# Graph attention over eight cores: own edge planes for two heads, products of 66 columns, and more compares on ScalarE

## The edit

For heads 2 and 3 the edges that are not in the head's plane get a plane of their own: VectorE makes it from the two comparison planes and the adjacency in one operation (`other_edges`, XOR with the fp8 code of 1, then AND), once per round. These heads' products take both levels of one kind of feature at once and put them in separate PSUM columns, which `attention` adds at the end with a reduce. The product with the adjacency now covers heads 0 and 1 alone. For each destination tile and round there are ten products of 66 columns. The numbers of heads that ScalarE compares (`ACT_HEADS`, `FIRST_HEADS`) change from 133 head-rounds in all to 176. The parts left out of the diff declare the semaphore `others_ready` and set the count of `epi` steps for the residual to 7.

```diff
--- before.py
+++ after.py
@@ -32,6 +32,8 @@
 PART = 2
 LAST_BY_TILE = 4
 CUT = 2.0 ** -6
+EDGE_WORD = 0x38383838
+OWN_HEADS = 2
 GROUPS = ((0, 1), (1, 2), (2, 4), (4, 8))
 
 
@@ -40,12 +42,12 @@
 
 PE_ORDER = "p0 d0 d1 d2 d3 s0 s1 s2 s3 s4 p1 s5 s6 s7 p2 p3 t p4 b p5 p6 p7".split()
 ACT_ORDER = "E p0 d0 d1 d2 d3 c0 p1 c1 p2 c2 p3 e0 p4 p5 e1 h0 p6 h1 p7 q e2 h2 e3 c3 h3".split()
-DVE_ORDER = ("l0 l1 l2 t0 l3 f0 f1 l4 f2 f3 l5 l6 c0 l7 c1 c2 a f4 k0 k1 b t1 f5 g f6 t2 w0 r1 m0 m1 w1 r2 m2 x0 t3 r3 x1 x2 "
-             "w2 c3 m3 w3 k2 k3 x3 f7").split()
+DVE_ORDER = ("l0 l1 l2 t0 l3 f0 f1 l4 f2 f3 l5 l6 c0 l7 c1 c2 a n0 f4 n1 k0 k1 b t1 f5 g f6 t2 w0 r1 m0 m1 w1 r2 m2 x0 t3 r3 x1 x2 "
+             "w2 c3 m3 n2 w3 n3 k2 k3 x3 f7").split()
 ROW_HEADS = (3, 2, 1, 0)
 EARLY_ROUNDS = 4
-ACT_HEADS = (2, 2, 2, 2, 3, 2, 2, 2)
-FIRST_HEADS = (2, 2, 1, 2, 2, 2, 2, 1)
+ACT_HEADS = (3, 3, 3, 2, 3, 3, 3, 3)
+FIRST_HEADS = (2, 2, 1, 2, 2, 2, 2, 2)
 
 
 def gat_resnorm(nc, xT, x_own, adj, w_nat_in, w_t_in, att_src, att_dst, bias, out):
@@ -59,8 +61,10 @@
     V = FO + 1
     HALF = 2 * V
     SPAN = 2 * HALF
-    ALONE = HEADS * HALF
-    SUMS = ALONE + HEADS * V
+    OWN = HEADS - OWN_HEADS
+    ALONE = OWN * HALF
+    SHARED = ALONE + OWN * V
+    SUMS = SHARED + OWN_HEADS * 2 * HALF
     BANK = 512
     PER_BANK = BANK // EXT
     NH = ND // BANK
@@ -83,7 +87,7 @@
 
         feat = sb("feat", [P, NT, HEADS, SPAN], F16)
         adj8 = sb("adj8", [P, ADJ_RING, ND], F8)
-        masks = sb("masks", [P, RING, HEADS, ND], F8)
+        masks = sb("masks", [P, RING, HEADS + OWN_HEADS, ND], F8)
         hs = sb("hs", [P, NT, EXT])
         d_rows = sb("d_rows", [P, HEADS, ND])
         val = sb("val", [P, VALS, PIECE * HF])
@@ -133,12 +137,15 @@
 
 
         hs_flat = hs[:, :, :].rearrange("p t k -> p (t k)")
-        by_head = ps[:, :, 0:ALONE].rearrange("p t (h q v) -> p t h q v", h=HEADS, q=2)
-        all_edges = ps[:, :, ALONE:SUMS]
+        by_head = ps[:, :, 0:ALONE].rearrange("p t (h q v) -> p t h q v", h=OWN, q=2)
+        all_edges = ps[:, :, ALONE:SHARED]
+        own_sums = d_rows[:, :, :].rearrange("p h n -> p (h n)")[:, 0:DT * 2 * OWN_HEADS * V].rearrange(
+            "p (t o q v) -> p t o q v", t=DT, o=OWN_HEADS, q=2)
+        own_head = ps[:, :, SHARED:SUMS].rearrange("p t (c l v) -> p t c v l", c=2 * OWN_HEADS, l=2)
         y = hs_flat[:, 0:DT * HF].rearrange("p (t k) -> p t k", t=DT)
         main_rows = hs_flat[:, DT * HF:DT * (HF + HEADS * V)].rearrange("p (t k) -> p t k", t=DT)
         main = main_rows.rearrange("p t (h v) -> p t h v", h=HEADS)
-        mask_words = masks[:, :, :, :].rearrange("p r h n -> p r (h n)").bitcast(U32).rearrange("p r (h n) -> p r h n", h=HEADS)
+        mask_words = masks[:, :, :, :].rearrange("p r h n -> p r (h n)").bitcast(U32).rearrange("p r (h n) -> p r h n", h=HEADS + OWN_HEADS)
         adj_words = adj8[:, :, :].bitcast(U32).rearrange("p r (o n) -> p r o n", o=1)
         by_level = feat[:, :, :, :].rearrange("p t h (l k v) -> p t l k h v", l=2, k=2)
         by_kind = feat[:, :, :, :].rearrange("p t h (l k v) -> p l k t h v", l=2, k=2)
...
@@ -356,13 +364,19 @@
             def products(jt, t):
 
                 slot, nodes = jt % RING, slice(t * P, (t + 1) * P)
-                for h in range(HEADS):
+                for h in range(OWN):
                     for level in range(2):
                         pe.matmul(ps[:, t, h * HALF:(h + 1) * HALF], masks[:, slot, h, nodes],
                                   feat[:, jt, h, level * HALF:(level + 1) * HALF],
                                   start=jt == 0 and h == 0 and level == 0, stop=False, skip_group_check=True)
+                for h in range(OWN, HEADS):
+                    for kind in range(2):
+                        first = SHARED + (2 * (h - OWN) + kind) * HALF
+                        plane = h + kind * OWN_HEADS
+                        pe.matmul(ps[:, t, first:first + HALF], masks[:, slot, plane, nodes], by_level[:, jt, :, kind, h, :],
+                                  start=False, stop=False, skip_group_check=True)
                 for level in range(2):
-                    mm = pe.matmul(ps[:, t, ALONE:SUMS], adj8[:, jt % ADJ_RING, nodes], by_level[:, jt, level, 1, :, :],
+                    mm = pe.matmul(ps[:, t, ALONE:SHARED], adj8[:, jt % ADJ_RING, nodes], by_level[:, jt, level, 1, 0:OWN, :],
                                    start=False, stop=jt == NT - 1 and level == 1, skip_group_check=True)
                 if jt == NT - 1:
                     mm.then_inc(sums_done, 1)
@@ -499,12 +513,22 @@
                     op = comparison(i, h)
                 op.then_inc(cmp_v, 1)
 
+            def other_edges(i):
+                slot = i % RING
+                dve.wait_ge(cmp_v, i + 1)
+                if act_heads(i) > OWN:
+                    dve.wait_ge(cmp_s, by_scalar(i))
+                dve.wait_ge(adj_in[i % ADJ_RING], 16 * (i // ADJ_RING + 1))
+                dve.scalar_tensor_tensor(out=mask_words[:, slot, HEADS:HEADS + OWN_HEADS, :],
+                                         in0=mask_words[:, slot, OWN:HEADS, :], scalar=EDGE_WORD,
+                                         in1=adj_words[:, i % ADJ_RING, :, :].to_broadcast([P, OWN_HEADS, ND // 4]), op0=ALU.bitwise_xor,
+                                         op1=ALU.bitwise_and).then_inc(others_ready, 1)
+
             def keep_edges(i):
                 slot = i % RING
-                dve.wait_ge(cmp_v, i + 1)
+                dve.wait_ge(others_ready, i + 1)
                 dve.wait_ge(cmp_s, by_scalar(i))
-                dve.wait_ge(adj_in[i % ADJ_RING], 16 * (i // ADJ_RING + 1))
-                dve.tensor_tensor(mask_words[:, slot, :, :], mask_words[:, slot, :, :],
+                dve.tensor_tensor(mask_words[:, slot, 0:HEADS, :], mask_words[:, slot, 0:HEADS, :],
                                   adj_words[:, i % ADJ_RING, :, :].to_broadcast([P, HEADS, ND // 4]),
                                   ALU.bitwise_and).then_inc(masks_ready, 1)
 
@@ -591,33 +615,39 @@
                 dve.wait_ge(prep, 8)
 
             for what in DVE_ORDER:
-                {"t": terms, "r": relative, "w": weights, "m": multiply, "x": low, "c": compare, "k": keep_edges,
+                {"t": terms, "r": relative, "w": weights, "m": multiply, "x": low, "c": compare, "k": keep_edges, "n": other_edges,
                  "l": largest, "f": compare_last_head, "a": maxima, "b": maxima_of_all, "g": references}[what[0]](int(what[1:] or 0))
 
-            EPI = 6
+            EPI = 7
 
             def attention(k):
                 tiles = part(k)
                 dve.wait_ge(sums_done, tiles.stop)
                 if k == 0:
                     dve.wait_ge(q_ready, 1)
-                dve.tensor_tensor(main[:, tiles, :, :], by_head[:, tiles, :, 0, :],
-                                  q_own[:, tiles, :].rearrange("p t (h o) -> p t h o", o=1)
-                                  .to_broadcast([P, PART, HEADS, V]), ALU.mult).then_inc(epi, 1)
+                dve.tensor_reduce(own_sums[:, tiles, :, :, :].rearrange("p t o q v -> p t (o q) v"), own_head[:, tiles, :, :, :], AX.X, ALU.add).then_inc(epi, 1)
+                dve.tensor_tensor(main[:, tiles, 0:OWN, :], by_head[:, tiles, :, 0, :],
+                                  q_own[:, tiles, 0:OWN].rearrange("p t (h o) -> p t h o", o=1)
+                                  .to_broadcast([P, PART, OWN, V]), ALU.mult)
                 dve.wait_ge(epi, k * EPI + 1)
-                dve.scalar_tensor_tensor(out=main_rows[:, tiles, :], in0=all_edges[:, tiles, :], scalar=1.0,
-                                         in1=main_rows[:, tiles, :], op0=ALU.mult, op1=ALU.add).then_inc(epi, 1)
+                dve.tensor_tensor(main[:, tiles, OWN:HEADS, :], own_sums[:, tiles, :, 0, :],
+                                  q_own[:, tiles, OWN:HEADS].rearrange("p t (h o) -> p t h o", o=1)
+                                  .to_broadcast([P, PART, OWN_HEADS, V]), ALU.mult).then_inc(epi, 1)
                 dve.wait_ge(epi, k * EPI + 2)
-                dve.tensor_tensor(main[:, tiles, :, :], main[:, tiles, :, :], by_head[:, tiles, :, 1, :],
+                dve.tensor_tensor(main_rows[:, tiles, 0:OWN * V], main_rows[:, tiles, 0:OWN * V], all_edges[:, tiles, :], ALU.add)
+                dve.tensor_tensor(main[:, tiles, OWN:HEADS, :], main[:, tiles, OWN:HEADS, :], own_sums[:, tiles, :, 1, :],
+                                  ALU.add).then_inc(epi, 1)
+                dve.wait_ge(epi, k * EPI + 3)
+                dve.tensor_tensor(main[:, tiles, 0:OWN, :], main[:, tiles, 0:OWN, :], by_head[:, tiles, :, 1, :],
                                   ALU.subtract).then_inc(epi, 1)
 
-                dve.wait_ge(epi, k * EPI + 3)
+                dve.wait_ge(epi, k * EPI + 4)
                 dve.reciprocal(inv_den[:, tiles, :], main[:, tiles, :, FO]).then_inc(epi, 1)
-                dve.wait_ge(epi, k * EPI + 4)
```

(9 more changed lines are left out.)

## The computation

```python
h_prime = (x @ weight.T).reshape(n, heads, f_out)            # x 8192 x 128, 4 heads of 32
alpha_src = jnp.sum(h_prime * att_src, axis=-1)
alpha_dst = jnp.sum(h_prime * att_dst, axis=-1)
C = alpha_src[None, :, :] + alpha_dst[:, None, :]
adj_t = adj_matrix.T[..., None]                              # adj 8192 x 8192, zeros and ones
tau = adj_t * jnp.exp(jnp.maximum(0.2 * C, C))
att_weights = tau / jnp.sum(tau, axis=1, keepdims=True)
z = jnp.einsum('mnh,nhf->mhf', adj_t * att_weights, h_prime)
return _layernorm(x + z.reshape(n, heads * f_out) + bias)
```

## Baseline

| what | value |
| --- | --- |
| time before, median of 2 runs | 257.02 us (256.24 to 257.79) |
| time of the profiled execution | 255.02 us |
| its span on the slowest core (core 0) | 253.3 us |
| TensorE busy | 224.8 us, 89% of the span |
| VectorE busy | 221.7 us, 88% |
| ScalarE busy | 175.7 us, 69% |
| ScalarE compares (L406) | 133, 1137 ns each on average |
| VectorE compares (L484) | 123, 787 ns each |
| VectorE AND of the planes (L507) | 64, 1262 ns each |
| chain that ended last, by engine | PE 82%, DVE 8%, DMA 3% |
| first operation of the last `attention` step | starts at 243.21 us |
| mean granted TensorE clock, core 0 | 0.969 of full speed |

### Profiler output for the unedited kernel

The page is one execution under the profiler, slowest core; times in us unless marked ns, Lnnn a source line. Parts: engine busy times, 40 slices in busy tenths (PEclk is TensorE's granted clock), DMA queues, the critical chain, the costliest instruction groups (busy, mean ns, idle before and its releaser), DMA issues.

```text
span 253.3 us, 11537 instructions; the slowest of 8 cores (246.4 to 253.3 us)
## 1 busy us (share of the span) xinstructions
PE 224.8 (89%) x5335; PEld 218.4 (86%) x5335; DVE 221.7 (88%) x319; ACT 175.7 (69%) x197; POOL 58.9 (23%) x93
## 2 busy tenths in 40 slices
PE   0699994884999999999999999999999999999920
PEld 0557984883999999999999999999999999999920
DVE  0669999999999999999999999999999998901880
ACT  2058888893989598879959896988798768600040
POOL 1009500010311111122111133344542000030351
PEclk9999998899799999999999999999999999999975
DMA  5997999976366566676655766656666200000011
GB/s 76 276 331 43 71 78 81 86 102 61 23 47 45 46 48 48 50 49 50 44 47 45 49 45 47 48 43 50 48 47 52 23 5 3 3 5 3 4 44 41
DMA packets 13265, 14.58 MB, mean 58 GB/s; under 512 B 1568, under 2 KB 12192, under 8 KB 13216
## 3 DMA queue, kind: packets, MB, share of 16 engines
q0 software_dynamic: 9216, 8.39, 46.8%
q1 hardware_dynamic: 3712, 5.44, 8.2%
q10 hardware_dynamic: 288, 0.00, 0.1%
HBM read 38.47 MB, written 0.52 MB: 154 GB/s over the span
## 4 chain that ended last, share of the span: by engine, by line
PE 82%; DVE 8%; DMA 3%; issue 3%; ACT 1%; POOL 0%; SPq 0%; POOLq 0%; DVEq 0%
PE ps L361 51%; PE ps L365 25%; PE ps L341 3%; DMA feat<-in_xT 3%; PE ps L329 2%; DVE val L513 1%; DVE feat L520 1%; DVE masks L507 1%; DVE masks L484 1%; ACT masks L406 1%; ACT hs L419 0%; DVE stats L637 0%; PE ps L316 0%; DVE hs L608 0%; DVE hs L611 0%
## 5 line engine op out<-in xcount | busy, mean ns | idle before, releaser
L361 PE MATMUL ps<-feat,masks 128*128 128x66 f16 x4096 | 195.2, 194 | 8.0 <-issue 4.3
L361 PEld LDWEIGHTS ps<-feat,masks 128*128 128x128 fp8e4 x4096 | 180.7, 98 | 8.5 <-issue 8.5
L406 ACT ACTIVATE masks<-d_rows,s_all 128x1024 fp8e4<-128x1024 f32 x133 | 141.3, 1137 | 7.8 <-PE ps L365 7.7
L365 PE MATMUL ps<-feat,adj 128*128 128x132 f16 x1024 | 145.8, 224 | 0.9 <-issue 0.9
L484 DVE TENSOR_SCALAR masks<-d_rows,s_all 128x1024 fp8e4<-128x1024 f32 x123 | 89.9, 787 | 2.7 <-PE ps L365 1.7
L266 POOL DMA_DIRECT2D adj<-in_adj x64 | 48.5, 762 | 144.7 <-PE ps L365 128.3
L507 DVE TENSOR_TENSOR masks<-masks,adj 128x1024 uint32<-128x1024 uint32 x64 | 80.5, 1262 | 0.0
L365 PEld LDWEIGHTS ps<-feat,adj 128*128 128x128 fp8e4 x1024 | 66.2, 97 | 1.0 <-issue 1.0
L413 ACT ACTIVATE feat<-val 128x1024 f16<-128x1024 f32 x16 | 17.4, 1087 | 23.5 <-DVE val L513 23.5
L329 PE MATMUL ps<-w_ext,feat 128*128 128x136 f32 x128 | 18.2, 303 | 2.5 <-DMA feat<-in_xT 2.0
L520 DVE TENSOR_TENSOR feat<-val,feat 128x1024 f16<-128x1024 f32 x16 | 20.0, 1256 | 0.0
(11 more groups left out here) (60 smaller groups left out, 41.7 us busy)
## 6 DMA issues: line engine op xcount, KB each, us to landing
adj<-in_adj POOLq DMA_DIRECT2D x64, 128.0 KB, 4.8
feat<-in_xT SPq DMA_DIRECT2D x8, 512.0 KB, 11.0
xb<-in_x_own SPq DMA_DIRECT2D x1, 512.0 KB, 8.0
out_rows<-hs SPq DMA_DIRECT2D x4, 128.0 KB, 1.8
w_nat<-in_w_nat SPq DMA_DIRECT2D x1, 64.0 KB, 2.8
w_ext<-in_w_t SPq DMA_DIRECT2D x1, 64.0 KB, 3.6
bias_rows<-in_bias SPq DMA_DIRECT2D x1, 64.0 KB, 10.5
att<-in_att_src ACTq DMA_DIRECT2D x1, 0.5 KB, 2.9
```

The lines of the kernel that those rows point to most:

```text
L361: pe.matmul(ps[:, t, h * HALF:(h + 1) * HALF], masks[:, slot, h, nodes], feat[:, jt, h, level * HALF:(level + 1) * HALF], start=jt == 0 an ...
L365: mm = pe.matmul(ps[:, t, ALONE:SUMS], adj8[:, jt % ADJ_RING, nodes], by_level[:, jt, level, 1, :, :], start=False, stop=jt == NT - 1 and ...
L406: op = act.activation(masks[:, i % RING, h, :], d_rows[:, h, :], ACT.Relu, bias=s_all[:, i, h:h + 1], saturate=False)
```

## On the chip

The kernel now needs 4.5% more time.

The changed kernel takes 267.06 us (median of 11 runs, 266.29 to 268.11); the kernel before took 255.96 us in the runs beside it (median of 10). The ratio is 1.045, with a 95% interval of 1.041 to 1.049 (the two medians alone give 1.043): slower by 4 to 5%. The profiled execution took 267.12 us, with a span of 265.2 us on its slowest core.

What follows compares the result with a forecast made beforehand. The prediction took ScalarE's compares to set the end: the last attention step near 251.5 instead of 243.2 us, plus about 0.7 us for the longer combination, sum +9 us. It forecast 266 us, range 260 to 271.

Steps and rivals of the forecast that it cites:

- TensorE's saving: Steady rounds: ten products take 0.325 us per tile instead of 0.37, some 25 us less work over 512 tile-rounds.
- the limit of the steady rounds: Kernel before, steady rounds: TensorE is the limit, at 0.37 us per destination tile and 3.0 us per round.
- ScalarE's sum: From 46.5 us: 169 compares and 12 copies, 189 us, plus some 4 us wait; last compare near 240 us.
- VectorE is not the later engine: Steady rounds: VectorE trades 43 compares of 0.66 us for 64 operations of 0.6 us, going at about 3.0 us a round.
- The tail: After the last compare: 1.7 us, then 29 tile-rounds, 9.4 us; last attention step near 251.5 instead of 243.2 us.
- the longer combination: After the last attention step starts: the longer combination adds about 0.7 us.
- the sum: Whole kernel: the later last attention step and the longer combination together make +9 us.
- The clock: In TensorE's gaps: a lower granted clock could add a little; no size given.

## Looking back

### Why the prediction was right, and which term was too small

**Main cause.** The kernel became slower because the planes come later than TensorE wants them, and the engine that is late is ScalarE. It compares 176 head-rounds instead of 133, at 1.04 us from start to start, and ends the last one at 238.9 instead of 220.6 us on the slowest core. The new split alone, put into the kernel before, cost 5.5 us (260.43 against 254.96). With the new split and the new products, but no planes made for the other edges, the time was the same 260.43 us, so at ScalarE's pace the products brought nothing. Making these planes cost another 6.6 us (267.06 against 260.43, of which up to 1 us may lie between the two series of runs, as the kernel before took 255.96 and 254.96 us beside them), mostly because it makes ScalarE start its long run of compares 2.0 us later and wait 3.46 us for VectorE's first multiply. Behind the split itself lies the same VectorE operation, 44.2 us of busy time: it forced the shift, since with the old split the changed kernel took 284.3 us. Seven compares handed back in the changed kernel gave 5.1 us, and then VectorE was full too (30.00 of 30 us). That a split in between would not have saved the change is read from both engines being full; only these three splits were run.

**TensorE's saving.** The prediction put a destination tile's ten products at 0.325 us instead of 0.37, some 25 us less work in all. The trace has 0.315 us at full clock (neighbouring tiles start at 151.35, 151.66 and 151.98 us), where the kernel before has 0.37; over 512 tile-rounds that is 28 us less. The saving is real, but no more than 9.6 us of it could reach the end, and at the new split none did. The prediction called TensorE the limit of the steady rounds before. VectorE was just as full there (30.00 of 30 us in each stretch from 60 to 210 us), so with the new products, the old split and no planes for the other edges the kernel took 245.4 us: VectorE's last AND ended 1.6 us earlier, and most of the rest came behind it, where TensorE had seven rounds of work left before and 3.6 now. By the Trainium skill, TensorE: Matmul & The Clock Gate, section "Wait — 56ns, not 53.3ns?", back-to-back matmuls start N / 2.4 GHz + 2.5 ns apart at the full clock. For 66 columns that is 30 ns, an estimate from the page; the trace has 31.5 ns (0.315 us / 10), 5% more.

**ScalarE's sum.** The prediction counted 169 compares of 1.05 us and 12 copies of 1.0 us from 46.5 us on, one wait of 4 us, and so a last compare near 240 us. Measured: 238.9 us on the slowest core, from a start at 47.8 us, with a wait of 3.46 us. The price of a compare did not change when the engine was full (1133 ns against 1137). By the Trainium skill, ScalarE: Activation LUTs, section "What ACT_TABLE_LOAD costs", an ACTIVATE with a pointer bias takes about (N + 335) / 1.2 ns and back-to-back ones overlap by about 93 ns; for N = 1024 these give 1133 and 1040 ns, and the trace agrees with both: 1133 ns, and 1.04 us from start to start.

**VectorE.** The prediction estimated 0.6 us for the new operation and said that VectorE is not the later engine. It is 0.61 us from start to start (199.49 to 200.10 us), 0.69 us long, and VectorE has gaps of 8.7 us in all from 60 to 240 us. Taking the operation out did not change the pace of ScalarE. The margin is thin, though: with one compare in eight rounds handed back VectorE is full.

**The tail.** This is the term that was too small. The prediction gave 1.7 us from the last compare to the last plane, then 9.4 us for TensorE's last 29 tile-rounds, with the last attention step right behind them near 251.5 us (its terms add up to 251.1), and 0.7 us for the longer combination, counted once. The last AND ended at 240.9 us, 0.8 us before the 241.7 us that this gives, but the last attention step starts at 254.5: 13.6 us instead of 9.4. TensorE is done at 251.7 us; it is not the one that is waited for. VectorE's first step needs only five of the 29 tile-rounds, and waits 3.03 us for them. They run at half clock, 0.55 us each instead of 0.315 (TensorE starts them at 240.95 us after a gap of 1.84 us), which costs 1.2 us. Then VectorE passes through its steps by itself: the combination is 2.80 us from one to the next (it was 2.3 us long before), the mean and variance for the layer norm lie between, and the four steps start at 243.9, 246.7, 250.2 and 254.5 us, 10.6 us from first to last. In the kernel before, this was 9.8 us already (233.4 to 243.2 us).

So the last step came 3.0 us later than forecast, and +11.9 us between the two profiled spans came out where the sum said +9. That 267.06 us stands so near the forecast of 266 is in part luck: the prediction started from 257.02 us for the kernel before, which took 255.96 us in more runs.

**The clock.** The prediction said that a lower clock in TensorE's gaps could add a little. It did fall. In the steady rounds it cost nothing: one run of the changed kernel with 0.83 to 0.85 of the clock on four of its cores took 267.59 us against the median of 267.06, and with the gaps filled by further products, on a chip that granted most cores only some 0.8 of the clock up to 180 us, the last compare and the time (266.4 us) stayed within 1.3 us of where they were. Behind the last plane it cost the 1.2 us told above, and these reach the last attention step: on five cores of the kernel with the filled gaps the last tiles were done at full clock, and the way from the last AND to that step was 12.4 instead of 13.6 us.

### What to carry to other kernels

When one engine seems to bound a steady stage, read the others in that stage and not by their share of the span: VectorE had 88% of the span and 30.00 of 30 us in the stage. Then divide the new work of each engine by the number of rounds and compare it with the round that the relieved engine would have: here 2.5 us a round for TensorE against 3.1 to 3.4 us for ScalarE, so the saving could not arrive. Work moved between two suppliers has two prices (a compare is 0.66 us on VectorE and 1.04 us on ScalarE), so a split that is needed after a change can be a loss without it; test the two parts crosswise. Where the stage's consumer becomes fast, look at the step behind it: an epilogue that was hidden between its outputs turns into a chain of its own.

### What the runs showed of the hardware

TensorE's granted clock fell in the middle of a burst that followed a short gap, and later came back in the middle of a burst. The timeline of TensorE in the changed kernel, in one round and in the last burst:

```profile
151.02 0.30 PE L369 MATMUL ps<-feat,masks 128*128 128x66 f16 x4 [2.05 <-DVE masks L531]
...
151.35 0.29 PE L369 MATMUL ps<-feat,masks 128*128 128x66 f16 x4
...
151.66 0.29 PE L369 MATMUL ps<-feat,masks 128*128 128x66 f16 x4
...
153.50 0.41 PE L369 MATMUL ps<-feat,masks 128*128 128x66 f16 x4
...
154.05 0.41 PE L369 MATMUL ps<-feat,masks 128*128 128x66 f16 x4
...
243.70 0.41 PE L369 MATMUL ps<-feat,masks 128*128 128x66 f16 x4
...
244.25 0.32 PE L369 MATMUL ps<-feat,masks 128*128 128x66 f16 x4
...
244.59 0.29 PE L369 MATMUL ps<-feat,masks 128*128 128x66 f16 x4
```

After a gap of 2.05 us the tiles are at first 0.31 us apart, at 2.4 GHz; from 152.4 us on they are 0.55 us apart, which is 1.2 GHz (66 columns in 55 ns). In the last burst they are 0.55 us apart up to 244.25 us and 0.31 us from 244.59 us on. The granted clock of the stretch from 150 to 180 us is 0.94. With the gaps partly filled, core 2 had 1.00 in each stretch from 90 to 240 us, where core 2 of the changed kernel had 0.94 from 150 to 180 us and 0.89 from 210 to 240 us. In the slow burst a round takes longer (8 tiles of 0.55 us, 4.4 us) than ScalarE needs for its planes (13.5 us for four rounds, 3.4 us each, at most), and the ring takes it up: the gaps at full clock leave TensorE the time to catch up, which is why the lower clock costs nothing until the last plane.
